# Shared expert in pieces of four token tiles, router scores by tanh, and integer expert numbers kept behind the token's row

**Profiler page.** The page is one execution under the profiler, slowest core; times in us unless marked ns, Lnnn a source line. Parts: engine busy times, 40 slices in busy tenths (PEclk is TensorE's granted clock), DMA queues, the critical chain, the costliest instruction groups (busy, mean ns, idle before and its releaser), DMA issues.

```text
span 224.7 us, 5508 instructions
## 1 busy us (share of the span) xinstructions
PE 210.3 (94%) x1509; PEld 184.1 (82%) x1509; DVE 163.9 (73%) x615; ACT 130.9 (58%) x408; POOL 115.7 (52%) x163
## 2 busy tenths in 40 slices
PE   7996999799898999989999898999999999999993
PEld 7764676477575999979998798999999999889982
DVE  2666978979988687998457599777777777631684
ACT  3679999978866422432144765666666656541490
POOL 4457778668587677777300454345544455351000
PEclk9997999889999999999999999999999999999999
DMA  5889886699121132222223533444544544224996
GB/s 168 252 298 352 303 245 215 186 295 255 52 74 50 54 123 103 99 112 92 73 75 76 149 96 111 133 144 127 145 134 136 147 121 139 81 72 158 424 347 218
DMA packets 25597, 36.13 MB, mean 161 GB/s; under 512 B 5248, under 2 KB 20352, under 8 KB 25184
## 3 DMA queue, kind: packets, MB, share of 16 engines
q1 hardware_dynamic: 22160, 26.22, 38.4%
q0 software_dynamic: 3408, 9.57, 11.7%
HBM read 22.02 MB, written 13.75 MB: 159 GB/s over the span
## 4 chain that ended last, share of the span: by engine, by line
PE 58%; DVE 17%; ACT 9%; issue 5%; DMA 5%; SPq 3%; POOL 1%; POOLq 0%; DVEq 0%; ACTq 0%
PE bank L975 10%; PE bank L977 9%; PE bank L976 9%; PE bank L1073 8%; ACT att L570 5%; DMA sul_raw<-shared_upT 3%; PE bank L1128 3%; PE bank L1154 3%; DVE nb L705 2%; PE bank L1166 2%; DMA cr<-slot_rows 2%; PE bank L1001 2%; PE bank L990 2%; PE bank L1171 2%; PE bank L1170 2%
## 5 line engine op out<-in xcount | busy, mean ns | idle before, releaser
L529 POOL DMA_INDIRECT expert_out<-att,yi x39 | 38.2, 979 | 55.8 <-ACT att L536 55.8
L465 POOL DMA_INDIRECT slot_rows<-z_all,desti x32 | 32.9, 1027 | 9.3 <-issue 9.3
L570 ACT ACTIVATE att<-bank,nb 128x256 f32<-128x256 f32 x64 | 29.6, 489 | 1.0 <-DVE nb L705 1.0
L975 PE MATMUL bank<-uph,xh 128*128 x78 | 28.7, 368 | 1.5 <-DVE xl L908 0.8
L975 PE MATMUL bank<-zTh,suh 128*128 128x256 f32 (+1 forms) x96 | 29.5, 307 | 0.0
L977 PE MATMUL bank<-zTh,sul 128*128 128x256 f32 (+1 forms) x96 | 27.0, 281 | 0.0
L976 PE MATMUL bank<-zTl,suh 128*128 128x256 f32 (+1 forms) x96 | 26.9, 281 | 0.0
L634 ACT ACTIVATE att<-bank 128x176 f32<-128x176 f32 x39 | 12.4, 318 | 23.5 <-PE bank L977 23.5
L976 PE MATMUL bank<-upl,xh 128*128 x78 | 25.2, 323 | 0.0
L977 PE MATMUL bank<-uph,xl 128*128 x78 | 25.1, 322 | 0.0
L705 DVE TENSOR_REDUCE nb<-bank 128x2 f32<-128x512 f32 x32 | 20.6, 684 | 5.0 <-PE bank L990 4.8
(11 more groups left out here) (141 smaller groups left out, 601.8 us busy)
## 6 DMA issues: line engine op xcount, KB each, us to landing
cr<-slot_rows SPq DMA_DIRECT2D x39, 136.0 KB, 2.1
y_all<-expert_out SPq DMA_DIRECT2D x3, 1024.0 KB, 9.2
upl_raw<-up_wT SPq DMA_DIRECT2D x8, 352.0 KB, 3.9
cr<-ctx_kv SPq DMA_DIRECT2D x16, 128.0 KB, 4.0
crT<-ctx_kvT SPq DMA_DIRECT2D x16, 128.0 KB, 3.1
dnl_raw<-down_wT SPq DMA_DIRECT2D x8, 256.0 KB, 5.2
out<-x_all SPq DMA_DIRECT2D x16, 128.0 KB, 2.0
x_all<-x SPq DMA_DIRECT2D x1, 1024.0 KB, 9.2
```

The source lines that it names most:

```text
L465: nc.gpsimd.indirect_dma_start(slot_rows, bass.IndirectOffsetOnAxis(ap=desti[:, k, t:t + 1], axis=0), z_all[:, t, :], None).then_inc(sent, 16)
L529: nc.gpsimd.indirect_dma_start(expert_out, bass.IndirectOffsetOnAxis(ap=yi[:, t:t + 1], axis=0), ys[t % 3], None).then_inc(y_out[t % 3], 16)
L570: last = nc.scalar.activation(att[:, j, m:m + D], ps_s[j][b][:, c * D:(c + 1) * D], ACT.Exp, bias=nb[:, j, n:n + 1], accum_out=rs[:, j, n: ...
L975: mm(o, ah, bh, start=(n == 0), stop=False)
```

**Old kernel.**

| | before |
|---|---|
| median time of 3 runs | 224.41 us |
| profiled execution, time / span | 226.39 / 224.7 us |
| mean granted TensorE clock | 0.984 |
| PE busy | 210.3 us (94%), 1509 matmuls |
| PE weight load busy | 184.1 us (82%) |
| DVE busy | 163.9 us (73%), 615 instructions |
| ACT busy | 130.9 us (58%), 408 instructions |
| GpSimd busy | 115.7 us (52%), 163 instructions |
| chain that ended last | PE 58%, DVE 17%, ACT 9% |

**Reference program.**

```python
x = x + xattn(layernorm(x), ctx, ctx)            # softmax over 256x256 channel scores, 32 batches of 64 tokens
xf = layernorm(x).reshape(-1, 256)
y, g = split(xf @ shared_gw.T)                   # shared expert, 2 x 352 columns
shared = (silu(g) * y) @ shared_dw.T
scores = sigmoid(xf @ gate_w.T)                  # 8 experts
_, topk_idx = top_k(scores + gate_bias, 2)
w = take_along_axis(scores, topk_idx); w = w / sum(w)
out = sum over e of (silu(g_e) * u_e) @ down_w[e].T * w_e      # 176 hidden channels each
x = x + shared + out
```

**Modification.** The shared expert is cut into 12 pieces of one hidden chunk for four tiles (512 columns), with the gate and the up product in a bank each, instead of 24 pieces of 256 columns in one bank. Nine of these pieces and the downs of tiles 0 to 9 stand ahead of the experts, in the order of the list `AFTER`; the downs of tiles 10 and 11 stand at the first slot. The other three pieces stand behind the last slots, one after the other, followed by the downs of tiles 12 to 15. DVE adds the shared outputs two tiles at a time, and its work on the experts' outputs (`tails`) comes behind all the pieces. The router's logits go through tanh(x/2) in ACT, and DVE makes the sigmoid of it with one multiply and add, with no reciprocal. `max_index` writes the experts' numbers as integers straight into the columns behind each token's row, with no copy that turns them into floats.

```diff
-    GT = 2
+    GT = 4
...
-        tidx = sb("tidx", [P, NT, E], U32)
...
-        fidx = z_all[:, :, D + 1:D + 1 + K]
+        s_sg = crT[:, :, :, :, :].rearrange("p n c b s -> p (n c b s)").rearrange("p (j t) -> p j t", j=2)
+        tidx = z_all[:, :, D + 1:D + 1 + E].bitcast(U32)
+        fidx = tidx[:, :, 0:K]
...
-        s_gu = [bank[0], bank[1], bank[2]]
-        s_dn = [bank[3][:, 0:D], bank[4][:, 0:D]]
+        s_gu = [(bank[0], bank[1]), (bank[2], bank[3])]
+        s_dn = [bank[4], bank[5]]
...
-        late_gu = [bank[3], bank[6], bank[1]]
-        late_dn = [bank[i][:, 0:D] for i in (0, 4, 2, 5, 7, 3)]
+        other_gu = {8: (bank[7], bank[2]), 9: (bank[3], bank[6]), 10: (bank[0], bank[1]), 11: (bank[4], bank[2])}
+        late_dn = [bank[i][:, 0:D] for i in (3, 6, 0, 1)]
...
+        AFTER = [("up", 0), ("up", 1), ("up", 2), ("up", 3), ("down", 0), ("up", 4), ("down", 1), ("up", 5), ("up", 6),
+                 ("up", 7), ("down", 2), ("up", 8), ("down", 3), ("down", 4)]
+        BESIDE = 5
+        EARLY, LATE = range(9), range(9, NG * SC)
+        FOLDED = list(range(2 * BESIDE + 2, NT))
...
-        WEIGH_TO = [0, 0, 0, 2, 4, NT, NT, NT, NT]
-        TAIL_TO = [0, 0, 0, 2, 4, 6, 8, 10, 10]
+        WEIGH_TO = [0, 0, NT]
...
-                    nc.scalar.activation(el[:, p - 4, :], logits, ACT.Exp, scale=-1.0).then_inc(el_done, 1)
+                    nc.scalar.activation(el[:, p - 4, :], logits, ACT.Tanh, scale=0.5).then_inc(el_done, 1)
...
-                link(nc.vector.tensor_scalar(sg[:, t, :], el[:, t, :], 1.0, None, ALU.add))
-                link(nc.vector.reciprocal(sg[:, t, :], sg[:, t, :]))
+                link(nc.vector.tensor_scalar(sg[:, t, :], el[:, t, :], 0.5, 0.5, ALU.mult, ALU.add))
...
-                return mark(nc.vector.tensor_copy(fidx[:, t, :], tidx[:, t, 0:K]))
+                return mark(last)
...
+            def shared_add(j):
+                dve.wait_ge(sdn_done, 2 * j + 2)
+                x = x_all[:, 2 * j:2 * j + 2, :].rearrange("p t d -> p (t d)")
+                nc.vector.tensor_tensor(x, s_dn[j % 2][:, :], x, ALU.add).then_inc(sacc_done, 2)
...
             for n in LATE:
                 shared_piece(n)
-                tails(tails_after(n))
-            tails(range(tails_after(LATE[-1]).stop, NT))
+            tails(range(NT))
...
-                elif n >= 3:
-                    pe.wait_ge(shm_done, n - 2)
+                elif n >= 2:
+                    pe.wait_ge(shm_done, n - 1)
...
                 for h in range(2):
-                    last = three(gu(n)[0:m, h * GN:(h + 1) * GN],
+                    last = three(gu(n)[h][0:m, :],
                                  [(suh[:, d, f], sul[:, d, f], zTh[:, d, t], zTl[:, d, t]) for d in range(DC)])
...
+            def pair(j):
+                shared_down(2 * j)
+                shared_down(2 * j + 1)
...
                 if s == 0:
-                    shared_piece(PAUSE - 1)
+                    pair(BESIDE)
...
                 if s == SLOTS + 1:
-                    piece_up(LATE[0])
-
-            piece_downs(LATE[0])
+                    shared_up(LATE[0] // SC, 0)
             for n in LATE[1:]:
-                shared_piece(n)
+                shared_up(n // SC, n % SC)
+            for t in FOLDED:
+                shared_down(t)
             for t in FOLDED:
                 add_weighed(t)
```

More of the change, by code:

```diff
@@ L132, in xattn_moe_kernel @@
         srow = sb("srow", [1, SLOTS], I32)
-        s_sg = sb("s_sg", [P, 2, GN])
         s_hm = sb("s_hm", [P, 2, SC, GN])
@@ L146, in xattn_moe_kernel @@
         leap = q[0:1, :, :].rearrange("p j d -> p (j d)")[:, 0:SLOTS * E].rearrange("p (s e) -> p s e", e=E)
-        fidx = z_all[:, :, D + 1:D + 1 + K]
+        s_sg = crT[:, :, :, :, :].rearrange("p n c b s -> p (n c b s)").rearrange("p (j t) -> p j t", j=2)
+        assert NL * DC * B2 * S == 2 * GN
+        tidx = z_all[:, :, D + 1:D + 1 + E].bitcast(U32)
+        fidx = tidx[:, :, 0:K]
         att_flat = att[:, :, :].rearrange("p j c -> p (j c)")
@@ L248, in xattn_moe_kernel, with weighed_after @@
         SEND_STEP, SEND_LATER = sending()
[L250 to L258, removed]
-        def after(p):
[L261 to L267, removed]
+        AFTER = [("up", 0), ("up", 1), ("up", 2), ("up", 3), ("down", 0), ("up", 4), ("down", 1), ("up", 5), ("up", 6),
+                 ("up", 7), ("down", 2), ("up", 8), ("down", 3), ("down", 4)]
+        BESIDE = 5
+        EARLY, LATE = range(9), range(9, NG * SC)
+        SILU = EARLY[-1]
+        STEPS = range(STEPS.start, NT + len(AFTER))
+        def after(p):
+            return AFTER[p - NT] if p >= NT else (None, None)
         def gu(n):
-            return bank[7] if n == PAUSE - 1 else (s_gu if n in EARLY else late_gu)[n % 3]
-        EARLY_DOWNS = sum(len(DOWNS[n]) for n in EARLY)
-        assert not DOWNS[PAUSE - 1]
+            return other_gu[n] if n in other_gu else s_gu[n % 2]
+        FOLDED = list(range(2 * BESIDE + 2, NT))
         def dn(t):
-            return late_dn[t - FOLDED[0]] if t in FOLDED else s_dn[t % 2]
+            return late_dn[t - FOLDED[0]] if t in FOLDED else s_dn[t // 2 % 2][:, t % 2 * D:(t % 2 + 1) * D]
         def y_ready(t):
             return yk_in[[i for i, (a, b) in enumerate(YG) if a <= t < b][0]], 16
-        FOLDED = [t for n in LATE for t in DOWNS[n]]
-        assert FOLDED == list(range(FOLDED[0], NT)) and FOLDED[0] % 2 == 0
-        WEIGH_TO = [0, 0, 0, 2, 4, NT, NT, NT, NT]
-        TAIL_TO = [0, 0, 0, 2, 4, 6, 8, 10, 10]
[L290 to L294, removed]
+        WEIGH_TO = [0, 0, NT]
+        def weighed_after(n):
+            i = n - LATE[0]
+            return range(WEIGH_TO[i - 1] if i else 0, WEIGH_TO[i])
         FIRST_SPLIT, LAST = DC + 1, E - 1
@@ L309, in down_split @@
         def down_split(p):
-            e = p - NT - NL - GT
+            e = p - NT - NL - 2
             return e if 0 <= e < LAST else None
@@ L538, in shared_piece @@
             def shared_piece(n):
[L539 to L549, removed]
+                m = CHUNK[n % SC]
+                act.wait_ge(sup_done, n + 1)
+                if n >= 2:
+                    act.wait_ge(shm_done, n - 1)
+                if n < SILU:
+                    nc.scalar.activation(s_sg[0:m, n % 2, :], gu(n)[0][0:m, :], ACT.Tanh, scale=0.5).then_inc(ssg_done, 1)
+                else:
+                    nc.scalar.activation(s_sg[0:m, n % 2, :], gu(n)[0][0:m, :], ACT.Silu).then_inc(ssg_done, 1)
             def expert_high(e, down):
@@ L615, in _ @@
                     expert_high(down_split(p), True)
-                if after(p) is not None:
-                    shared_piece(after(p))
+                kind, n = after(p)
+                if kind == "up":
+                    shared_piece(n)
             for s in ESTEPS:
@@ L626, in _ @@
                     copy(xh[:, s % 2, :], e_xt[s % 2]).then_inc(exh_done, 1)
-                if s == 0:
-                    shared_piece(PAUSE - 1)
                 if slot(s - 1):
@@ L658, in _ @@
                 shared_piece(n)
-                for t in tails_after(n, WEIGH_TO):
+                for t in weighed_after(n):
                     weigh_second(t)
@@ L738, in route_scores @@
                 link(last)
+                if r == 0:
+                    dve.wait_ge(ztail_done, 1)
                 for i in range(a, b):
                     last = nc.vector.max_index(tidx[:, i, :], top[:, i, :], sbias[:, i, :])
-                link(last)
-                if r == 0:
-                    dve.wait_ge(ztail_done, 1)
-                return mark(nc.vector.tensor_copy(fidx[:, t, :], tidx[:, t, 0:K]))
+                return mark(last)
             def route_pick(r, marked):
@@ L812, in shared_piece @@
             def shared_piece(n):
[L813 to L833, removed]
+                m = CHUNK[n % SC]
+                dve.wait_ge(ssg_done, n + 1)
+                h = s_hm[0:m, n // SC % 2, n % SC, :]
+                if n % SC == 0 and n // SC >= 2:
+                    dve.wait_ge(sdn_done, GT * (n // SC - 1))
+                g, u = [b[0:m, :] for b in gu(n)]
+                if n < SILU:
+                    link(nc.vector.scalar_tensor_tensor(s_sg[0:m, n % 2, :], s_sg[0:m, n % 2, :], 1.0, u, ALU.add, ALU.mult))
+                    nc.vector.scalar_tensor_tensor(h, s_sg[0:m, n % 2, :], 0.5, g,
+                                                   ALU.mult, ALU.mult).then_inc(shm_done, 1)
+                else:
+                    nc.vector.tensor_tensor(h, s_sg[0:m, n % 2, :], u, ALU.mult).then_inc(shm_done, 1)
+            def shared_add(j):
+                dve.wait_ge(sdn_done, 2 * j + 2)
+                x = x_all[:, 2 * j:2 * j + 2, :].rearrange("p t d -> p (t d)")
+                nc.vector.tensor_tensor(x, s_dn[j % 2][:, :], x, ALU.add).then_inc(sacc_done, 2)
             def down_low(e):
@@ L886, in _ @@
                     dve.wait_ge(const_done, 9)
-                if after(p):
```

(37 more changed lines are left out.)

**Effect.** The kernel now needs 3.9% more time.

The changed kernel takes 234.39 us (median of 10 runs, 231.78 to 236.22) against 224.92 us before (10 runs, 223.47 to 226.74): the ratio is 1.039, 95% interval 1.0338 to 1.0443. It is slower by 8.8 us, worked out as 0.039 x 224.9. Its mean granted clock was 0.985, that of the ten timed runs 0.960 to 0.978, so the profile shows a little less of what the lower clock costs than the median has.

The account below looks back on a forecast made before the run. PE was taken to bound nearly the whole span, sharing the last stretch with the loads of the experts' outputs and DVE. Later slots, shorter attention and fewer final folds gained 0.4 of 224.4 us, perhaps more: 223.8 us, range 221.3 to 226.3.

Parts of the forecast that it names:

- strongest counter-case: Routing steps: two pairs of banks for three banks let PE wait for DVE; slots 2 us later, 226.4 us; no own chance.
- The forecast sum: Whole kernel: slots about 0.7 us later, attention about 0.8 us shorter, last fold at 221.3 against 221.76 us; 0.4 us gained.
- The pace of the wide matmuls: Shared expert's pieces on PE: a 512-column matmul starts every 0.23 us, so columns and not instructions set the pace.
- The experts' first matmul: First slot: the pair of downs takes 2.6 us where a 1.4 us piece stood; slots start steadily about 0.7 us later.
- The router's lighter work: Routing on DVE: no reciprocal and no copy takes about 0.8 us off the attention.
- PE's wait for the last piece's product: End of the kernel: PE waits about 1.5 us for this product, while losing 1.7 us of identity products.
- A wide piece ahead of the last down product: Last slot: it costs 1.35 us more; last product, scatter and loads come about 1.25 us later in all.
- the rows of `y_all` which land last: End of the kernel: they land at 218.7 us, before at 217.4; four tiles instead of six are folded from there.
- ACT's last weighings: End of the kernel: four weighings of 0.43 us, with folds of 0.44 us behind them, the last at 221.3 us.

**Why the prediction was wrong.**

The prediction was 223.8 us, practically no change, with a range of 221.3 to 226.3 us; 234.4 us were measured.

**The main cause.** In the changed kernel PE waits twice, for 2.12 and 2.31 us, ahead of the third and the fourth wide piece of the shared expert, for DVE's product of the piece two before. DVE isn't busy in that time: it was idle for 2.73 us ahead of the first of those products and for 5.20 us ahead of the second, because in its program that product stands behind the low part of the transposed rows, and that needs transposes that PE makes only behind the next piece. Three banks had left PE one piece more of room; two pairs don't. With only DVE's two operations exchanged, so that the product comes first, the changed kernel took 224.52 us, 0.9997 of the time before. The old kernel with nothing but the wait of two buffers in place of three took 234.17 us. The one shows that without this order the loss is gone, the other that with it the wait of two buffers brings the loss, without any wide piece.

**The clock added more than half as much again.** Behind the first wait matmuls of 512 columns start 0.43 us apart instead of 0.23 us, and the granted clock of 80 to 85 us is 0.66 as a mean: the engine, at full speed (2.4 GHz) until then, had fallen to the lower level (1.2 GHz) at 80.9 us, 1.3 us after it set in again behind an idle stretch of 2.12 us. It was back at 84.3 us, fell again at 87.7 us, right behind the second wait, and was back for good at about 91.2 us. With PE kept busy by matmuls on the identity in those two waits, for as long as it had waited, the clock stayed at 1.00 from 75 to 95 us and the kernel took 229.5 us. Of the 8.0 us by which the stretch from the last attention product to the first slot is longer than with the product first, 3.1 us are the clock's and 4.9 us the waits', in the profiled executions (by the ratios of the timed runs 3.9 and 4.9 us, with 1.7 us of play). The Trainium skill, in the page "TensorE: Matmul & The Clock Gate", Part 1, describes a gate that lets only part of the pulses through unless the engine has lately been active, and names idle time as what brings it back to 1.2 GHz. The run with PE kept busy in the waits agrees with that, and so does one with twice as many of these matmuls (232.2 us): the clock didn't fall between 75 and 95 us in either.

**The step that failed.** The prediction named this way as its strongest counter-case: two pairs of banks let PE wait for DVE in the routing steps, the slots start 2 us later, 226.4 us. That two pairs of banks make PE wait for DVE, in the steps in which DVE also does routing work, was right, and two things were not. It was taken for a matter of the routing steps; but DVE was idle ahead of both products, and what counts is the order in which it takes its work. The Trainium skill, in the page "PSUM — Partial Sum Buffer", says in the section "Engine vs sequencer instructions" that VectorE's queue is strictly first in, first out; the trace agrees, with a product whose inputs had been ready since 74.67 us and which began at 78.20 us. And its size was taken as 2 us, where the waits alone cost 4.9 us and the clock 3.1 us. The forecast sum itself held no wait at all between the last attention product and the first slot, and so this term, put at nothing, is the step that failed: it measured 8.0 us.

**Terms that held.** The pace of the wide matmuls was forecast as 0.23 us and is 0.23 us. The experts' first matmul was to come 0.7 us later with respect to the attention; without the waits it came 45.9 us behind the last attention product, against 45.1 before, so 0.8 us. The router's lighter work was put at 0.8 us; with that part of the change alone the old kernel took 223.50 us, 0.9953 of its time, 1.1 us less. PE's wait for the last piece's product was forecast as 1.5 us and is 1.4 us. A wide piece ahead of the last down product was to cost 1.35 us: the last two down products lie 3.35 us apart (196.10 and 199.45 us, with DVE's product first), against 2.00 us before. From the experts' first matmul to the last down product, though, only 0.5 us more passed (84.4 against 84.0 us). With the product first, then, the whole came within 0.7 us of the forecast 223.8 us; terms a little too high and a little too low cancel in that.

**The end.** It was forecast that the rows of `y_all` which land last would hold back the last fold, and that the end would be 0.4 us earlier than before. By the trace of the changed kernel ACT waited 1.5 us for that load ahead of its last weighings, and from the last down product to the end of the last fold 20.0 us passed against 20.9 before, a gain of 0.9 us where the forecast came to 1.7 us (19.2 us, from its last product at 202.1 us to its last fold at 221.3 us). Of the 0.8 us between the two, 0.5 lie behind the start of ACT's last weighings: 3.1 us passed from it to the end of the last fold, where the forecast had 2.6. With the first late piece put behind the last down product, on top of the exchanged order, the kernel took 223.06 us instead of 224.52, so that piece did delay the end by way of the loads.

**What to carry to other kernels.**

When a change takes away a buffer, follow, for each engine that must hand one back, what stands ahead of that work in its program and whether any of it depends on the engine that waits: it is a wait around a ring, and neither busy shares nor the length of the product show it. Then look at whether the waiting engine is TensorE, and count the clock as well as the wait; here it added 3.1 us to 4.9 us in the profile. Less work on every engine is no gain if the order lets one of them wait.

**What the runs showed of the hardware that wasn't expected.**

Idle stretches of PE under 2.2 us were enough to bring the granted clock to half: in the changed kernel after 2.12 us (at half about 1.3 us after the matmuls set in again), and in the old kernel with the wait of two buffers after 1.58 us (at half from about 79.2 us, and 0.50 from 80 to 90 us). The length of one gap doesn't decide it alone. In that same run a later gap of 1.43 us, at 106 us, left the clock at 1.00. And at 43 us a gap of 1.29 us, at the same place of the same code, was followed by 0.50 in the profiled execution of the old kernel (44 to 46 us) and by 1.00 in that of the old kernel with the wait of two buffers. So two executions can differ in what an equal gap costs; what decides it was not tried.

A matmul of 512 columns starts 0.231 us after the one before, one of 256 columns 0.118 us: the time goes with the columns, and halving the number of matmuls by doubling their width saves 2% in these products.
